# Gated linear attention with a routed FFN: values projected once and spread by SBUF transfers, first norm's squares on ScalarE, new order of a unit and of the drain

**Profiler page.** One profiled execution on the slowest core, in us unless ns is written; L12 is line 12 of the kernel. 1 busy time (PEld: TensorE's weight loads), 2 busy tenths in 40 slices (PEclk: granted clock), 3 DMA queues, 4 the chain that ended last, 5 costly groups with the idle time before them and its releaser, 6 DMA issues. The chain is left out here.

```text
span 574.4 us, 13874 instructions
## 1 busy us (share of the span) xinstructions
PE 505.1 (88%) x3431; PEld 409.2 (71%) x3432; DVE 430.0 (75%) x1488; ACT 329.2 (57%) x746; POOL 303.6 (53%) x296
## 2 busy tenths in 40 slices
PE   5799999999999999655999999999969999992892
PEld 2366666666666666454999999999969999992330
DVE  1799999999999999977866666666626666660595
ACT  1566666666666777523555555555525555552287
POOL 0000766666666666667766666666635566664021
PEclk9999999999999999975999999999979999997797
DMA  8400111111111111122322222222332222212795
GB/s 291 146 20 19 57 57 56 57 57 57 56 56 56 56 39 37 40 60 63 91 79 83 74 78 74 80 82 74 107 98 60 74 75 70 78 46 66 281 345 186
DMA packets 41279, 49.96 MB, mean 87 GB/s; under 512 B 7039, under 2 KB 29828, under 8 KB 41248
## 3 DMA queue, kind: packets, MB, share of 16 engines
q1 hardware_dynamic: 32608, 32.60, 18.8%
q0 software_dynamic: 8640, 17.00, 9.0%
HBM read 27.19 MB, written 23.29 MB: 88 GB/s over the span
## 5 line engine op out<-in xcount | busy, mean ns | idle before, releaser
L411 POOL DMA_INDIRECT expert_rows<-yres,slot x128 | 144.8, 1131 | 133.4 <-ACT yres L535 56.1
L426 POOL DMA_INDIRECT expert_out<-yo,fdst x142 | 150.7, 1061 | 95.3 <-ACT yo L589 71.4
L808 PE MATMUL ps<-w2s,kv 128*128 x1136 | 139.1, 277 | 0.0
L808 PEld LDWEIGHTS ps<-w2s,kv 128*128 128x128 f32 x1136 | 133.8, 193 | 0.0
L637 PE MATMUL ps<-xs,wx 128*128 128x512 f32 x256 | 124.2, 610 | 3.1 <-DVE soft L859 1.7
L793 PE MATMUL ps<-xb,state_r 128*128 128x256 f32 x852 | 120.7, 291 | 2.4 <-DVE xb L1184 2.4
L793 PEld LDWEIGHTS ps<-xb,state_r 128*128 128x128 f32 x852 | 107.7, 193 | 2.8 <-DVE xb L1184 2.8
L577 ACT ACTIVATE kv<-ps 128x512 f32<-128x512 f32 x142 | 84.9, 598 | 28.1 <-PE ps L793 13.4
L589 ACT ACTIVATE yo<-ps,fw 128x128 f32<-128x128 f32 x142 | 44.4, 364 | 90.9 <-PE ps L808 90.9
L677 PEld LDWEIGHTS ps<-others_c,state 128*128 128x128 f32 x512 | 60.8, 199 | 27.2 <-DVE state L892 25.3
L882 DVE TENSOR_TENSOR_SCAN state<-dec,kv 128x512 f32<-128x512 f32 x64 | 77.9, 1219 | 0.7 <-ACT dec L472 0.3
(11 more groups left out here) (129 smaller groups left out, 583.7 us busy)
## 6 DMA issues: line engine op xcount, KB each, us to landing
xl<-expert_rows SPq DMA_DIRECT2D x71, 131.0 KB, 2.1
xs<-x SPq DMA_DIRECT2D x16, 256.0 KB, 2.8
state<-expert_out SPq DMA_DIRECT2D x16, 256.0 KB, 4.7
w1s<-expert_out SPq DMA_DIRECT2D x16, 256.0 KB, 5.4
out<-yres SPq DMA_DIRECT2D x16, 256.0 KB, 3.3
expert_out<-yo,fdst POOLq DMA_INDIRECT x142, 2.3
w1s<-w SPq DMA_DIRECT2D x1, 2048.0 KB, 10.3
w2s<-w SPq DMA_DIRECT2D x8, 256.0 KB, 5.8
```

Source lines behind the costliest of these rows:

```text
L411: pool.indirect_dma_start(out=rows, out_offset=bass.IndirectOffsetOnAxis(ap=slot[:, s % 2, m:m + 1], axis=0), in_=yres[:, s * TL + t, :], ...
L426: pool.indirect_dma_start(out=ybuf, out_offset=bass.IndirectOffsetOnAxis(ap=fdst[:, s.of(RB), t:t + 1], axis=0), in_=yo[:, s.of(RB), t, :] ...
L808: mm = nc.tensor.matmul(ps[:, 5 + s.par, t * P:(t + 1) * P], hb[:, s.par, f, t * P:(t + 1) * P], w2s[:, bass.ds(e, 1), f, :].rearrange("p ...
```

**Starting point.**

| | before |
|---|---|
| median of 3 runs | 575.27 us (574.19 to 576.41) |
| profiled execution: time, span | 576.29 us, 574.4 us |
| busy: TensorE, VectorE, ScalarE, GpSimd | 88%, 75%, 57%, 53% |
| attention units, stretch 100 to 150 us: VectorE busy | 49.96 of 50 us |
| expert stage, stretch 310 to 400 us: TensorE busy | 90.00 of 90 us |
| ScalarE, PSUM to SBUF: 128x512 (ks) and 128x128 (yo) | 598 ns, 364 ns each |
| ScalarE idle before the lrs chain of a unit (lln, 15 of them) | 21.4 us |
| SyncE, issue of one 256 KB load in the last stage | 0.50 us |
| the same load, from issue to landing (state<-expert_out) | 4.7 us |
| VectorE's first product kv of unit 0 and of unit 1 | at 17.05 and 29.00 us |

**Task.**

```python
# x: (32, 256, 128); H=16 heads, DK=4, DV=8; E=8 experts, top 2, F=512; all float32
q, k, v = split(x @ Wq), split(x @ Wk * SCALE), split(x @ Wv)
log_gate = log_sigmoid(split(x @ Wg1 @ Wg2)) / 16
state = state * exp(log_gate)[..., None] + k[..., :, None] * v[..., None, :]   # over the 256 steps
o = einsum('bhd,bhde->bhe', q, state)
o = (o - mean(o)) * rsqrt(var(o) + EPS)                # per head
a = silu(x @ Wg + bg) * o @ Wo
x = layernorm(x + a)                                   # the first norm
logits = x @ gate_w.T                                  # top 2 of 8 experts, softmax of the two
y = sum over the two experts of w * (silu(x @ w1[e]) @ w2[e])
out = layernorm(x + y)
```

**Patch.**

- Values are projected once per unit (WV, one matmul in place of four), copied to SBUF by ScalarE (`vs`), and spread by 16 transfers of 32 partitions each, SBUF to SBUF, into a kv buffer that is now double; the product with the keys works in place. Rows are reordered so that the key dim is outermost.
- The mean is taken out of x and of Wo beforehand (ident_cen, wot times it), so the first norm needs squares alone: four Square activations with a sum on ScalarE replace bn_stats, bn_aggr and the shift on VectorE.
- The order inside a unit changes on TensorE, ScalarE and VectorE.
- The split of w1: ScalarE's leading part moves to turns 1 and 2, the rest part moves from VectorE to GpSimd, ahead of the first scatter. The load of w1 and w2 is issued after unit 0's spread.
- In the drain: the first tile's weights are copied, its rows transposed, split and multiplied while the last unit is still being finished; the padding rows are written after the first 4 tile loads in place of after 45.

```diff
-        kv = sb("kv", [P, G, UNIT])
+        vs = sb("vs", [P, UNIT])
+        kv = sb("kv", [P, 2, G, UNIT])
@@ sync
+            def spread_values(s, k):
+                sp.wait_ge(v_sb, s.n + 1)
+                wait(sp, scan_sb, (s.n - 1) * G)
+                for g in range(G):
+                    for k in range(DK):
+                        sp.dma_start(kv[k * 2 * H:(k + 1) * 2 * H, s.par, g, :], vs[g * 2 * H:(g + 1) * 2 * H, :]
+                                     ).then_inc(v_in[s.par], 16)
+            spread_values(Step(0, 0, XB), 0)
             sp.dma_start(w1s[:], w1.rearrange("e d f -> d e f")).then_inc(w1_in, 16)
...
-            steps(sp, XB, XB, UNITS, UNITS - 1, XB, load_x)
+            for k in range(UNITS):
+                if k + 1 < UNITS:
+                    spread_values(Step((k + 1) // XB, (k + 1) % XB, XB), k + 1)
+                if k >= 1 and k + XB - 1 < UNITS:
+                    load_x(Step((k + XB - 1) // XB, (k + XB - 1) % XB, XB), k + XB - 1)
...
-            steps(sp, 0, RB, FULL, FULL - 1, RB, load_rows)
+            for k in range(RB):
+                load_rows(Step(0, k, RB), k)
             sp.wait_ge(pad_sb, 1)
             for e in range(E):
                 ...
+            steps(sp, RB, RB, FULL, FULL - 1, RB, load_rows)
@@ gpsimd
+            for e in range(0, E, 2):
+                pool.wait_ge(w1hi_sb, e // 2 + 1)
+                nc.gpsimd.tensor_tensor(w1lo[:, e:e + 2, :], w1s[:, e:e + 2, :], w1hi[:, e:e + 2, :].bitcast(F32),
+                                        ALU.subtract).then_inc(w1lo_sb, 1)
@@ scalar
+            def copy_v(s, k):
+                if has(k, 0, UNITS):
+                    act.wait_ge(v_ps, s.n + 1)
+                    wait(act, v_in[1 - s.par], (s.half + s.par) * (G * DK * 16))
+                    nc.scalar.activation(vs[:], kbank, ACT.Copy).then_inc(v_sb, 1)
+            def squares(s, k, first):
+                if first == 2:
+                    act.wait_ge(wo_ps, s.n + 1)
+                    act.wait_ge(hss_sb, s.n + 1)
+                    wait(act, lln_sb, s.n)
+                else:
+                    act.wait_ge(rchain, s.n * 9 + 4)
+                for t in (first, first + 1):
+                    nc.scalar.activation(osq[:, t * P:(t + 1) * P], wbank[t], ACT.Square, scale=D ** -0.5,
+                                         accum_out=msq[:, t:t + 1]).then_inc(msq_sb, 1)
             def body(s, k):
-                row_fields(s - 2, k2)
                 decay_exp(s, k)
-                square(s - 1, k1)
                 layer_apply(s - 2, k2)
+                row_fields(s - 2, k2)
+                square(s - 1, k1)
+                copy_v(s + 1, kn)
                 head_root(s - 1, k1)
-                copy_k(s + 1, kn)
                 gates(s, k)
                 softplus_in(s + 1, kn)
+                softplus_exp(s + 1, kn)
+                copy_k(s + 1, kn)
+                squares(s - 1, k1, 2)
+                softplus_ln(s + 1, kn)
+                squares(s - 1, k1, 0)
                 copy_q(s + 1, kn)
...
-                softplus(s + 1, kn)
                 layer_root(s - 1, k1)
@@ tensor
             def body(s, k):
-                values(s, k, 1)
-                values(s, k, 2)
-                values(s, k, 3)
+                values(s + 1, kn)
                 residual(s - 1, k1)
-                keys(s + 1, kn)
+                decays(s + 1, kn)
...
                 positions(s - 2, k2)
                 turn_o(s - 1, k1)
-                decays(s + 1, kn)
-                values(s + 1, kn, 0)
-                queries(s + 1, kn)
+                keys(s + 1, kn)
                 project_o(s - 1, k1)
+                queries(s + 1, kn)
                 gate_inputs(s + 1, kn)
...
+            pe.wait_ge(gate_sb, UNITS)
+            pe.wait_ge(kv_sb, UNITS * G)
             turn_rows(Step(0, 0, RB), 0)
+            project_o(last, UNITS - 1)
+            hidden(Step(0, 0, RB), 0)
+            turn_rows(Step(0, 1, RB), 1)
+            positions(last, UNITS - 1)
...
+                if k == 1:
+                    pe.wait_ge(pad_sb, 1)
+                if k == 2:
+                    pe.wait_ge(y_sb, UNITS * TL)
@@ vector
-                    v.tensor_tensor(kv[:, g], vbank[g], ks[:, s.par], ALU.mult).then_inc(kv_sb, 1)
+                    v.tensor_tensor(kv[:, s.par, g], kv[:, s.par, g], ks[:, s.par], ALU.mult).then_inc(kv_sb, 1)
             def body(s, k):
                 log_sigmoid_d(s, k)
+                keys_values(s, k, 0)
+                keys_values(s, k, 1)
+                keys_values(s, k, 2)
                 one_hots(s - 2, k2)
-                keys_values(s, k, 0)
-                layer_shift(s - 2, k2)
                 scan(s, k, 0)
+                scan(s, k, 1)
                 head_sum(s - 1, k1)
-                keys_values(s, k, 1)
                 masks(s - 2, k2)
-                keys_values(s, k, 2)
+                scan(s, k, 2)
+                head_apply(s - 1, k1)
+                product(s, k, 0)
                 keys_values(s, k, 3)
-                head_apply(s - 1, k1)
-                scan(s, k, 1)
-                product(s, k, 0)
-                scan(s, k, 2)
-                row_diff(s - 2, k2)
+                product(s, k, 1)
+                apply_gate(s - 1, k1)
                 slot_terms(s - 2, k2)
-                apply_gate(s - 1, k1)
                 scan(s, k, 3)
-                product(s, k, 1)
+                slots(s - 2, k2)
                 product(s, k, 2)
+                top_two(s - 1, k1, 0)
                 product(s, k, 3)
+                row_diff(s - 2, k2)
+                top_two(s - 1, k1, 2)
                 mask_sums(s - 2, k2)
-                layer_stats(s - 1, k1)
-                top_logits(s - 1, k1)
-                slots(s - 2, k2)
-                layer_aggr(s - 1, k1)
-                top_experts(s - 1, k1)
+                logit_diff(s - 1, k1)
```

More of the change, by code:

```diff
@@ L123 @@
 DE = D + E
-SETUP = {"ident": P, "gate_w": E, "Wg1": 16, "Wv": D, "bg": 1}
-OTHERS = {"center": G * P, "tri": 2 * P, "numbers": 4 * E, "WoT": D, "Wo": D, "Wo_gate": E}
+SETUP = {"ident": P, "ident_cen": P, "gate_w": E, "Wg1": 16, "bg": 1}
+OTHERS = {"center": G * P, "tri": 2 * P, "numbers": 4 * E, "WoT": D}
 def build(nc, x, projections, setup, others, Wg2, w1, w2, out):
@@ L162, in columns @@
             return whole, parts
[L164 to L168, removed]
+        setup_c, (idn, _, gw, wg1, bgc) = columns("setup_c", SETUP)
+        others_c, (cen, tri_f, iota_e, wot) = columns("others_c", OTHERS)
+        idn_gw = setup_c[:, P:P + DE]
+        wo_wogw = sb("wo_wogw", [P, DE])
         cen = cen.rearrange("p (g d) -> p g d", g=G)
@@ L172, in build @@
         base_b = sb("base_b", [P, TL, E], BF16)
-        WK, WQ, WG, WD, WV = range(5)
-        wx = sb("wx", [P, WV + G, P])
+        WK, WQ, WG, WV, WD = range(5)
+        wx = sb("wx", [P, WD + 1, P])
         wg1t = sb("wg1t", [16, P])
@@ L260, in build @@
         const_in = sem("const_in")
-        expert_in = sem("expert_in")
+        w1_in, expert_in = sem("w1_in"), sem("expert_in")
         dump_in = sem("dump_in")
@@ L271, in build @@
         k_ps, d_ps, q_ps, z_ps, v_ps = (sem(s) for s in ("k_ps", "d_ps", "q_ps", "z_ps", "v_ps"))
-        k_sb, q_sb = sem("k_sb"), sem("q_sb")
+        k_sb, q_sb, v_sb = sem("k_sb"), sem("q_sb"), sem("v_sb")
+        v_in = [sem("v_in0"), sem("v_in1")]
         abs_sb, sexp_sb, sln_sb, lsd_sb, dec_sb, gate_sb = (
@@ L278, in build @@
         on_t, go_sb, wo_ps = sem("on_t"), sem("go_sb"), sem("wo_ps")
-        lchain, lln_sb, lrs_sb, lsh_sb, y_sb = (
-            sem(s) for s in ("lchain", "lln_sb", "lrs_sb", "lsh_sb", "y_sb"))
+        msq_sb, lln_sb, lrs_sb, y_sb = (sem(s) for s in ("msq_sb", "lln_sb", "lrs_sb", "y_sb"))
         w1hi_sb, w1lo_sb = sem("w1hi_sb"), sem("w1lo_sb")
@@ L301, in build @@
         ysum_sb, stored = sem("ysum_sb"), sem("stored")
-        CONSTS = [(setup_c[:], setup), (wg2[:], Wg2), (wx[:, WK:WG + 1, :], projections), (others_c[:], others)]
-        SET_UP = 6 + G
+        CONSTS = [(setup_c[:], setup), (wg2[:], Wg2), (wx[:, WK:WV + 1, :], projections), (others_c[:], others)]
+        SET_UP = 6
         SA = (0, XB, UNITS - 2, UNITS - 1, XB)
@@ L308, in build, with turned_bank @@
         block = ctx.enter_context(nc.Block())
+        def turned_bank(s, k):
+            return ps[:, 3 - k if k in (0, 1) else 4 + 3 * s.par, :]
         def settle(eng):
@@ L327, in _ @@
                 load_x(Step(0, k, XB), k)
-            sp.dma_start(w1s[:], w1.rearrange("e d f -> d e f")).then_inc(expert_in, 16)
+            def spread_values(s, k):
+                if not has(k, 0, UNITS):
+                    return
+                sp.wait_ge(v_sb, s.n + 1)
[5 more added lines that the diff above has]
+            spread_values(Step(0, 0, XB), 0)
+            sp.dma_start(w1s[:], w1.rearrange("e d f -> d e f")).then_inc(w1_in, 16)
             for e in range(E):
```

(180 more changed lines are left out.)

72 lines of the change are left out of this document (20 added, 52 removed).

**Effect.** The kernel now needs 3.6% more time.

| | before | after |
|---|---|---|
| median | 575.49 us (574.19 to 576.41, 4 runs) | 594.90 us (594.49 to 600.38, 4 runs) |
| ratio | | 1.0361 (95% interval 1.0298 to 1.0424) |
| profiled execution: span | 574.4 us | 592.8 us |
| unit 1 begins, unit 2 begins, unit 15 begins | 28.39, 42.69, 231.06 us | 32.86, 59.30, 261.83 us |
| mean length of units 4 to 14 | 14.48 us | 15.07 us |

A unit begins where VectorE starts its log sigmoid (L859 before, L910 after). The change made the kernel slower, by 3.6% in the ratio and by 19.4 us in the medians. The begins of the units tell where: 16.6 us are lost by unit 2, 7.7 us in units 2 and 3, and 6.5 us in the eleven units from 4 to 14; together 30.8 us. The drain and the expert stage then win back 12.4 us, which leaves the 18.4 us between the two spans.

A forecast was written before the change was run, and what follows sets the result against it. VectorE was taken to bound the attention units, with ScalarE close, and TensorE the expert stage. From 575.3 us, less 14 (units), 6 (drain) and 7 (padding), plus 5 (start), came 553 us, range 543 to 567.

The forecast's parts named there:

- The unit: 14.62 us to 13.7 us, 14 us saved: Attention units: less VectorE work gives 13.4 us, ScalarE holding it up a little makes 13.7; about 14 us saved over 15.
- The work that leaves VectorE: Attention unit: bn_stats (0.89 us), bn_aggr (0.39 us) and the small shift leave VectorE, about 1.2 us less what overlaps.
- 16 issues of at most 0.5 us each: Spread of unit 0's values at the start: a copy and 16 transfer issues, each taken as at most 0.5 us.
- The case for a slower kernel, about 587 us, chance 0.07: Units: if the spread binds, 16 issues at 1 us plus landing make a unit 16 us, 20 us more; slower, chance 0.07.
- The start, 5 us lost: First units: unit 0's values take a copy and 16 issues, unit 1's stand behind 4 MB of weights; 5 us lost.
- The drain, 6 us: After the units: first tile's products and VectorE's w1 splits leave a stretch with TensorE half idle at clock 0.50; 6 us saved.
- the padding, 7 us saved: Expert stage: the 5.3 us wait for rows behind the padding goes, with the slow clock after it; 7 us saved.
- the slow clock: TensorE's clock: 0.50 in the drain's half-idle stretch, and slow after the padding wait; counted within the 6 and 7 us savings.
- TensorE isn't the limit: Attention units: TensorE, at 13.8 us a unit before the change, loses three projections and does not set the pace.

**Why the prediction was wrong.**

**What cost the time, outright.** Forecast were 553 us, range 543 to 567; measured were 594.9, against 575.5 before. The kernel is 19.4 us slower by its medians because the spread of the values, 16 transfers issued one after the other on SyncE's queue, was on the path of the units: VectorE waited 29.1 us for spread values. With the same data spread by 5 issues, by way of DRAM, and nothing else changed, the kernel took 574.7 us in place of 594.9, and with the weights' loads moved away from the first spreads too, 567.2 us (ratio to the kernel before 0.984). A second loss is GpSimd's subtraction of w1, which blocked VectorE in units 2 and 3: with it alone left out, the time was 587.5 us. The gains of such runs overlap and aren't to be added.

**The unit: 14.62 us to 13.7 us, 14 us saved.** The step that failed. The prediction compared VectorE with ScalarE and TensorE, and in the sum took the spread as hidden behind them, at nothing. But the spread is on a round through four engines: VectorE's products and scans of unit n, TensorE's heads, ScalarE's square and then its copy of the values of unit n+2, SyncE's 16 issues, landing, and the products of unit n+2. That adds up to 29.3 us and more for two units, and units 5 to 14 took 15.19 us on the mean. With four transfers more per unit they took 16.47 us, half of the added issue time for each unit, as a round of two units must.

The work that leaves VectorE was sized a little too high. With the spread by 5 issues VectorE was busy in 135.87 of 140 us and a unit took 13.97 us; in the kernel before it was 139.66 of 140 us at 14.48 us a unit. That is 0.9 us of work less, where 1.2 had been forecast, and the 14.62 us were one unit, longer than the mean. So even without the round the term would have been 0.5 us a unit, about 8 us over 15 units and not 14.

**16 issues of at most 0.5 us each.** Mis-sized: the figure was read from a load of 256 KB from DRAM, and it was called a bound. An issue of 64 KB between two places in SBUF took 0.63 us, 2.0 us more for the 16. An estimate from the round says what hangs on that: with issues of 0.5 us it would be 27.3 us, in the longest rounds 28.8, or 13.7 to 14.4 us a unit, close to the 13.97 us that VectorE needs in any case.

**The case for a slower kernel, about 587 us, chance 0.07.** It named the right mechanism, but asked for 1 us an issue; 0.63 us was enough, because the spread can't start until TensorE's heads of the unit two before are done. That 587 lies near the measured 594.9 us is partly luck: it added 20 us over the units and 5 us at the start, and the runs show 14.2 us over units 2 to 14, part of it GpSimd's, and 16.6 us at the start.

**The start, 5 us lost.** Right in kind, three times too small: unit 2 begins 16.6 us later. Unit 0 waited 5.4 us for its values. Unit 1 waited 12.6 us, because 9 weight loads, 11.8 us of issue, stood ahead of its spread in the same queue. Without them it would still have been late: the copy for unit 1 waited until unit 0's values had landed, at 23.56 us, and with 10 us of issues and 1.5 us of landing its products would have come at about 35.7 us by this estimate, where they ran at 29.00 before. To issue them from another queue gained 4.5 us only: then their 4 MB were in flight beside the first spread, and its landing took 6.0 us in place of 1.5. With w1 loaded behind the spread of unit 1 and w2 from unit 4 on, in the kernel with 5 issues, unit 2 began at 46.15 us in place of 53.35. The same without the 5 issues was not tried.

**GpSimd's subtraction.** Not in the sum at all; it was read as work taken off VectorE. VectorE's product kv now reads both inputs from SBUF (before, one came from PSUM), and beside GpSimd's subtraction three of them took 6.20 us in place of 1.90. The Trainium skill, page "SBUF — State Buffer", section "Who interferes with whom", says that a VectorE instruction with two SBUF inputs contends with a GpSimd instruction that reads SBUF. The trace agrees, and adds the price here: 4.3 us for each pair of subtractions. With the subtractions left out the same three products took 1.89 us.

**The drain, 6 us, and the padding, 7 us saved.** Right in the sum, 12.4 us from the begin of the last unit to the end (343.3 to 331.0 us), but by luck: the two terms miss in opposite ways. Up to the first product with w2, 9.0 us were saved in place of 6. The expert stage from there to its last product saved 1.9 us in place of 7, because the padding's wait of 5.3 us didn't only go, it came back early in the stage as one of 3.15 us, with products of 2.85 us in place of 1.66 behind it. The last stage was 1.5 us shorter, which wasn't in the sum; why isn't shown. How the 9.0 us divide between the earlier first tile and the slow clock was not tried.

**TensorE isn't the limit.** Right: 38.7 of 50 us busy where it had 47.3.

**What to carry to other kernels.**

- Where transfers replace matmuls, write down the whole round from one use of the buffer to the next, through every engine's order, and put the number of issues times the issue's own measured length in it. An engine at 90% busy beside another at 73% says that neither sets the pace alone: look for a round between them.
- A queue issues in order: what is needed next goes ahead of what is needed in 200 us, and bulk loads are kept out of flight while the first small ones land.
- Before work moves to GpSimd, look at which VectorE instructions run at that time, and whether both of their inputs come from SBUF.

**What the runs showed of the hardware that was not expected.**

- The length of an issue on SyncE isn't set by its bytes: 0.63 us for 64 KB from 32 partitions to 32 partitions of SBUF (16 in 10.03 us), 0.44 us for 256 KB from DRAM to 32 partitions (4 in 1.74 us), 0.34 us for 256 KB from 128 partitions of SBUF to DRAM, and 1.40 us for 256 KB of w2 (8 in 11.21 us).
- The Trainium skill, page "DMA: Bandwidth & Descriptors", section "Issuing engines are not separate DMA queues", calls the time to initiate a transfer "usually small relative to the DMA itself". Here the measurement differs: 0.63 us of issue for each of 16 transfers, 10.0 us in all, against 1.5 us from the last issue to the landing. One such issue is not small beside its landing, and 16 in a row are several times as long.
- TensorE's granted clock fell with its gaps: 1.00 before (47.25 of 50 us busy), 0.93 after in the same stretch (38.71 of 50 us busy), that is part of the time at the level of 1.2 GHz. The 32 matmuls of the heads took 3.84 us at most times. Those of the last unit, behind a gap, took 6.25 us before and 6.21 us after, so this slow stretch is not the change's (timelines of TensorE, before and after):

```profile
243.91 6.25 PE L677 MATMUL ps<-others_c,state 128*128 128x128 f32 x32 [1.77 <-issue]
```

```profile
276.01 6.21 PE L730 MATMUL ps<-others_c,state 128*128 128x128 f32 x32 [1.64 <-issue]
```
